# Two of the eight expert passes and the second half's logits computed in the first turn of a recurrent layer, with the weights resident in SBUF and new issue orders

### What does this kernel compute?

```python
# recurrence, for each head, D = 128
def step(S, inputs):
    q_t, k_t, v_t, g_t, b_t = inputs
    S = S * jnp.exp(g_t)[..., None]
    kv = jnp.einsum('bhd,bhdv->bhv', k_t, S)
    delta = b_t[..., None] * (v_t - kv)
    S = S + k_t[..., None] * delta[:, :, None, :]
    o = jnp.einsum('bhd,bhdv->bhv', q_t, S)
    return (S, o)
...
out = _rmsn(out, EPS_NORM) * o_norm_w * jax.nn.sigmoid(gate)
return out.reshape(B, T, H * D) @ Wo.T
...
# mixture of 4 experts, D_MODEL = 128, D_FF = 512
gate_logits = jnp.einsum('bld,de->ble', x, Wg) + bg
idx = jnp.argmax(jax.nn.softmax(gate_logits, axis=-1), axis=-1)
h = jnp.einsum('bld,edf->belf', x, W1) + b1[None, :, None, :]
h = jax.nn.gelu(h, approximate=False)
y = jnp.einsum('belf,efd->beld', h, W2) + b2[None, :, None, :]
onehot = jax.nn.one_hot(idx, N_EXPERTS, dtype=x.dtype)
out = jnp.einsum('beld,ble->bld', y, onehot)
...
x = x + s * g          # g = silu of the mixture's output
```

### What does the change do?

Two of the four experts of the second 512 tokens (units 16 to 23, which are now experts 2 and 3) and the four logit products of these tokens move from LAST to a new list FIRST, which takes the place of the first TURN. All expert weights have SBUF buffers of their own and are loaded once; kst, vs and q2 are no longer shared with them, and the second load in LAST is gone. The comparison of the logits leaves a mask for the last step, and the choice is made in two parts, between experts 3 and 2 in FIRST and the rest in LAST. The lists TURN, FILL and LAST are otherwise new orders of steps.

```diff
-EARLY_EXPERTS = E1
-EARLY_UNITS = EARLY_EXPERTS * F1
-
-NARROW_UNITS = EARLY_UNITS + 2 * F1
+UNITS = GROUPS * E1 * F1
+
+ORDER = tuple((0, n) for n in range(E1)) + ((1, 2), (1, 3), (1, 0), (1, 1))
+
+FILL_UNITS, FIRST_UNITS = E1 * F1, (E1 + 2) * F1
+NARROW_UNITS = FIRST_UNITS + F1
...
 TURN = {
-    "pe": """L1a -C0d -C0s L1b -C1r +Pa -C1d Va H0b -C1s -C2r X1 -C2d L2a -C2s -C3r +Pk G1 -C3d L2b L3a -C3s -C4r
-        -C4d H1c -C4s L3b -C5r X2 -C5d Vb -C5s +Pq -C6r L4a -C6d G2 -C6s L4b -C7r L5a -C7d X3 Pg -Oa
-        -Ob G3 +Pv L5b X4 L6a H4a G4 L6b -Na X5 -Nb G5 +M0 +L0a +M2 +L0b -Wa -Wb X6 Ka Kb G6 +M4""".split(),
-    "act": """-C0d Sv e3 L1 -C1d +Ba +Ue -C2d +Ul X1 -C3d H +Pk Va -C4d L2 +F h4 -C5d L3 +Sk X2 Vb -C6d +Pq L4
-        -C7d +Z X3 Pg -Oa +Sq e5 -Ob +Pv L5 X4 +Q L6a L6b -Na X5 -Nb h6 X6 Ka Kb G6""".split(),
-    "dve": """-C0s -C1r G0 Y0 L0 -C1s -C2r L1 -C2s -C3r +E -C3s G1 -C4r +T01 -C4s +T02 -C5r +T03 L2 Y1 -C5s -C6r
-        L3 -C6s G2 -C7r +T11 Y2 +T12 +T13 L4 +D G3 +Sq Y3 +T21 L5 +T22 G4 +T23 Y4 L6a L6b +Dq -Ra
-        -Rb G5 -Wa Y5 -Wb +M3 Eg +M4 Eq""".split(),
-    "pool": """L1a L1b L2a L2b L3a L3b L4a L4b L5a -Oa -Ob L5b L6a L6b +L0a +L0b +J""".split(),
+    "pe": """L1a -C0d L1b -C0s -C1r +Pa -C1d -C1s H0b -C2r -C2d L2a Va -C2s -C3r X1 -C3d +Pk -C3s L2b G1 L3a -C4r Vb
+        -C4d L3b -C4s H1c X2 -C5r -C5d L4a -C5s +Pq -C6r G2 -C6d L4b -C6s L5a -C7r X3 -C7d Pg -Oa -Ob +Pv G3 L5b
+        X4 L6a G4 L6b X5 -Na -Nb G5 +M0 +M2 +L0a -Wa -Wb +L0b X6 Ka +M4 Kb G6""".split(),
+    "act": """h4 -C0d L1 Sv e3 H -C1d +Ba +Ue -C2d +Ul X1 Va -C3d +Pk L2 +F -C4d X2 L3 -C5d Vb +Pq -C6d +Sk L4 -C7d Pg
+        -Oa +Sq +Z X3 -Ob +Pv L5 X4 e5 L6a X5 L6b -Na -Nb h6 X6 +Q Ka Kb G6""".split(),
+    "dve": """-C0s -C1r G0 L0 L1 -C1s -C2r Y0 -C2s -C3r +E -C3s G1 -C4r +T01 L2 -C4s +T02 -C5r +T03 Y1 -C5s -C6r L3
+        -C6s G2 -C7r +T11 +T12 Y2 +T13 +D +Sq G3 L4 Y3 L5 +T21 G4 Y4 +T22 L6a +T23 L6b +Dq -Ra -Rb G5 Y5 -Wa +M3
+        -Wb +M4 Eg Eq""".split(),
+    "pool": """L1a L1b L2a L2b L3a L3b L4a L4b L5a -Oa L5b L6a -Ob L6b +L0a +L0b +J""".split(),
 }
 FILL = {
-    "pe": """Pa u0 b u1 l0 u2 Pk d0 u3 d1 u4 l1 u5 u6 d2 u7 l2 j5c Pq d3 d4 u8 d5 u9 d6 d7 d8 u10 u11 d9 u12 Pv
-        d10 u13 d11 l3 u14 d12 u15 d13 d14 j14c d15 M0 x L0a H0u M2 L0b M4""".split(),
-    "act": """Ba Ue b Ul v0 v1 v2 m0 Pk v3 v4 e0 m1 F v5 v6 v7 Pq v8 w0 v9 h1 Sk m2 Sq v10 Z v11 Pv w1 Q v12 v13
-        v14 m3 v15 h2 w2 w3 x""".split(),
-    "dve": """E T01 T02 T03 T11 T12 T13 Sq D Dq T21 T22 T23 s0 b x M3 M4""".split(),
-    "pool": """L0a L0b J x""".split(),
+    "pe": """Pa u0 b Pk u1 u2 d0 u3 u4 d1 d2 d3 u5 u6 l0 u7 Pq d4 d5 u8 u9 d6 l1 d7 d8 u10 Pv u11 l2 u12 d9 u13 u14
+        d10 d11 l3 u15 d12 d13 d14 M0 M2 d15 j14c L0a M4 L0b x""".split(),
+    "act": """e0 Ba Ue b v0 v1 v2 v3 Pk v4 Ul w0 v5 v6 v7 Pq m0 v8 v9 Sk Sq F m1 Pv v10 v11 w1 v12 m2 v13 Z w2 v14 m3
+        Q v15 w3 h2 x h1""".split(),
+    "dve": """b T01 T02 T03 E T11 T12 T13 D Sq T21 T22 Dq T23 s0 M3 s1 M4 x""".split(),
+    "pool": """J L0a L0b""".split(),
+}
+FIRST = {
+    "pe": """l4 Va +Pa L1a l5 L1b +Pk Vb L2a l6 l7 L2b H0b X1 u16 L3a u17 L3b G1 u18 +Pq u19 d16 L4a X2 u20 L4b d17
+        d18 L5a G2 L5b +Pv u21 X3 d19 u22 G3 L6a X4 u23 G4 d20 X5 L6b G5 d21 d22 d23 +L0a +M0 +L0b +M2 X6 Pg +M4
+        G6 Ka Kb""".split(),
+    "act": """Sv e3 H Va m4 +Ba m5 +Ue +Ul m6 m7 L1 +Pk v16 L2 Vb X1 v17 v18 +Pq L3 v19 +Sk X2 h6 L4 +F v20 v21 X3 +Pv
+        L5 v22 +Sq X4 w4 +Z X5 L6a h4 L6b +Q v23 w5 X6 Pg G6 x1 Ka Kb""".split(),
+    "dve": """G0 L0 Y0 +E L1 +T01 +T02 +T03 G1 L2 s2 L3 +T11 +T12 Y1 L4 +T13 G2 Y2 +D G3 +T21 L5 Y3 +Sq G4 Y4 L6a L6b
+        +T22 Eq +Dq +T23 G5 +M3 Y5 +M4 s3 Eg""".split(),
+    "pool": """L1a L1b L2a L2b L3a L3b L4a L4b L5a L5b L6a L6b +L0a +L0b +J x""".split(),
 }
 LAST = {
-    "pe": """-C0d H0a -C0s -C1r L1a L1b -C1d -C1s H0b -C2r -C2d X1 H1a -C2s L2a -C3r H1b -C3d H1c -C3s L2b L3a
-        -C4r G1 -C4d Va L3b -C4s X2 -C5r L4a -C5d G2 -C5s L4b -C6r Vb -C6d X3 -C6s L5a z0 L5b -C7r G3 -C7d u16
-        Pg -Oa X4 -Ob G4 -Na u17 d16 -Nb u18 X5 L6a L6b u19 d17 G5 -Wa d18 u20 X6 -Wb Ka u21 Kb d19 u22 G6 d20
-        C0d d21 C0s z1 u23 C1r u24 C1d l4 C1s u25 C2r d22 C2d d23 C2s u26 C3r d24 C3d l5 C3s u27 l6 C4r u28 C4d
-        d25 C4s u29 C5r u30 Oa C5d d26 C5s d27 C6r d28 C6d u31 l7 C6s d29 Sa C7r Na d30 C7d d31 Sb Ob Ia Nb Wa
-        Ib Wb""".split(),
-    "act": """-C0d L1 -C1d -C2d X1 H h7 -C3d L2 Sv -C4d Va y0 X2 L3 -C5d -C6d Vb X3 L4 -C7d Pg -Oa X4 z0 v16 -Ob
-        L5 z1 v17 e8 -Na v18 L6a X5 v19 e9 L6b -Nb v20 Ka v21 X6 Kb w4 G6 v22 C0d v23 C1d v24 C2d v25 w5 m4 v26
-        C3d m5 v27 m6 C4d C5d v28 Oa v29 C6d v30 v31 m7 e10 w6 Na C7d w7 Ob Nb h11 y1""".split(),
-    "dve": """-C0s -C1r G0 -C1s Y0 -C2r L0 -C2s -C3r L1 -C3s -C4r G1 -C4s L2 Y1 -C5r L3 -C5s G2 -C6r Y2 -C6s L4
-        -C7r G3 Y3 G4 Y4 L5 -Ra L6a G5 -Rb Y5 -Wa Eg -Wb L6b Eq C0s C1r C1s C2r C2s C3r C3s C4r C4s C5r C5s C6r
-        z1 ra C6s C7r s1 Ra s2 rb Rb Wa Wb""".split(),
+    "pe": """-C0d H0a -C0s L1a -C1r -C1d L1b -C1s -C2r X1 -C2d L2a -C2s G1 -C3r L2b -C3d -C3s L3a -C4r Va -C4d L3b
+        -C4s u24 -C5r -C5d X2 -C5s L4a -C6r G2 -C6d L4b -C6s Vb -C7r X3 -C7d L5a L5b Pg G3 -Oa -Ob X4 -Na L6a G4
+        L6b X5 -Nb G5 -Wa u25 X6 d24 -Wb Ka G6 Kb u26 C0d C0s d25 C1r d26 z0 C1d C1s u27 C2r u28 C2d C2s u29 C3r
+        d27 C3d C3s u30 C4r d28 C4d z1 Oa C4s u31 C5r d29 C5d d30 C5s d31 C6r C6d C6s Sa C7r Na C7d Ob Sb Nb Ia
+        Wa Ib Wb""".split(),
+    "act": """-C0d h11 H -C1d L1 X1 -C2d y0 -C3d Sv L2 -C4d -C5d L3 X2 Va h7 -C6d Vb -C7d L4 X3 L5 Pg -Oa -Ob X4 v24
+        L6a e10 -Na X5 L6b -Nb v25 X6 Ka G6 Kb C0d v26 C1d v27 C2d C3d w6 v28 v29 C4d v30 v31 C5d Oa z0 w7 C6d
+        e8 C7d Na Ob Nb y1""".split(),
+    "dve": """-C0s -C1r G0 Y0 -C1s L0 -C2r -C2s L1 -C3r -C3s G1 -C4r L2 Y1 -C4s -C5r -C5s -C6r L3 G2 -C6s Y2 -C7r G3
+        L4 Y3 L5 G4 Y4 -Ra G5 Y5 L6a -Rb Eg -Wa -Wb C0s L6b C1r C1s C2r C2s Eq C3r C3s C4r C4s C5r C5s C6r C6s
+        C7r ra Ra rb s4 Rb Wa Wb""".split(),
     "pool": """L1a L1b L2a L2b L3a L3b L4a L4b L5a L5b -Oa -Ob L6a L6b""".split(),
 }
...
+        mid_hid = [half_of(x[:, 1, :], n) for x in (kst, vs) for n in range(2)]
+        hid_late = [half_of(x[:], n) for x in (cv, al) for n in range(2)]
+        late_y = [half_of(ks[:, 0, :], n) for n in range(2)]
...
+        hidden = lambda n: (e_hid if n < FILL_UNITS else mid_hid if n < FIRST_UNITS else hid_late)[n % 4]
         e_b1, e_b2, e_bg = e_vec[:, 0:E1 * F1], e_vec[:, E1 * F1:E1 * (F1 + 1)], e_vec[:, E1 * (F1 + 1):E1 * (F1 + 2)]
-        b_up, b_down, b_logit = (b_l[0], b_l[1], b_g[0]), (b_g[1], b_o[0]), b_o[1]
+        b_ups = (b_l[0], b_l[1], b_g[0])
+        up_bank = lambda n: (b_ups[n % 3] if n < FILL_UNITS or n >= NARROW_UNITS else b_o[0] if n < FIRST_UNITS else b_x[0])
+        b_down = (b_g[1], b_o[0], b_g[1], b_o[0], b_o[1], b_o[1], b_x[1], b_g[1])
+        b_logit = (b_o[1], b_o[0])
         o_last, norm_last = b_o[::-1], (b_g[0], b_l[0])
-        down_late, l_late = (b_x[1], b_x[1], b_g[1], b_x[1]), b_x[0]
...
             for s in FILL[engine]:
                 step(s, 0, 0)
-            steps(0, 0, before=False)
+            for s in FIRST[engine]:
+                if s[0] == "+":
+                    step(s[1:], 1, 1)
+                else:
+                    step(s, 0, 0)
...
-            sp.wait_ge(stat, upto(stat, ITEMS - 1))
-            sp.wait_ge(sqr, upto(sqr, ITEMS - 1))
-            sp.wait_ge(qqd, upto(qqd, ITEMS - 1))
-            for n in range(2):
-                sp.wait_ge(dcopy, upto(dcopy, ITEMS - 2, 3 * n + 1))
-                sp.dma_start(w1_late[n].rearrange("p (e k) -> p e k", k=F1 * P),
-                             e["w1_in"][:, 2 * n:2 * n + 2]).then_inc(late_in, 16)
-                sp.wait_ge(dcopy, upto(dcopy, ITEMS - 2, 2 * n + 3))
-                sp.dma_start(w2_late[n].rearrange("p (e f k) -> p e f k", f=F1, k=P),
-                             e["w2_in"][:, 2 * n:2 * n + 2]).then_inc(late_in, 16)
-            sp.wait_ge(dcopy, upto(dcopy, ITEMS - 2, 6))
-            sp.dma_start(wg_late.rearrange("p (e k) -> p e k", k=P), e["wg_in"]).then_inc(late_in, 16)
...
             def experts(s, n):
-                g, e, f = n // (E1 * F1), n // F1 % E1, n % F1
                 if s == "u":
-                    narrow = EARLY_UNITS <= n < NARROW_UNITS
-                    after(pe, e_gelu, n if narrow else n - 2)
-                    w = unit_late(w1_late, n) if late(n) else chunk(e_w1[:, e], f)
-                    mm(b_x[0][:] if narrow else b_up[n % 3][:], w, xn[:, cols(g)]).then_inc(e_up, 1)
+                    (g, e), f = ORDER[n // F1], n % F1
+                    if n == FILL_UNITS:
+                        pe.wait_ge(e_log, 2 * E1)
+                    after(pe, e_gelu, n if FILL_UNITS <= n < NARROW_UNITS else n - 2)
+                    mm(up_bank(n)[:], chunk(e_w1[:, e], f), xn[:, cols(g)]).then_inc(e_up, 1)
                 if s == "d":
```

(125 more changed lines are left out.)

32 lines of the change are left out of this document (8 added, 24 removed).

### What did one profiled run look like?

One profiled execution on the slowest core, in us unless ns is written; L12 is line 12 of the kernel. 1 busy time (PEld: TensorE's weight loads), 2 busy tenths in 40 slices (PEclk: granted clock), 3 DMA queues, 4 the chain that ended last, 5 costly groups with the idle time before them and its releaser, 6 DMA issues.

```text
span 607.8 us, 21911 instructions; the slowest of 8 cores (586.4 to 607.8 us)
## 1 busy us (share of the span) xinstructions
PE 540.6 (89%) x9535; PEld 349.2 (57%) x9535; DVE 406.1 (67%) x676; ACT 373.6 (61%) x637; POOL 297.6 (49%) x331
## 2 busy tenths in 40 slices
PE   0888879987799999999989989998998998999997
PEld 0343434434467576656657666765765765776553
DVE  6899714475787757677876878877797686324216
ACT  4138767755555664766577577767747764447544
POOL 1000020029759547756785877686678678632000
PEclk9999878886678788899999999999999999579999
DMA  7900000000000000000000000000000002300000
GB/s 224 299 5 2 0 1 1 0 1 2 3 4 2 3 3 4 2 3 2 4 3 3 3 3 4 3 2 4 5 3 2 5 3 72 90 2 1 2 0 36
DMA packets 5376, 12.30 MB, mean 20 GB/s; under 512 B 480, under 2 KB 2592, under 8 KB 4896
## 3 DMA queue, kind: packets, MB, share of 16 engines
q1 hardware_dynamic: 5280, 10.89, 6.0%
HBM read 10.37 MB, written 0.52 MB: 18 GB/s over the span
## 4 chain that ended last, share of the span: by engine, by line
PE 66%; DVE 10%; issue 5%; ACT 5%; POOL 0%; DVEq 0%; SPq 0%; ACTq 0%; POOLq 0%
PE bank L398 49%; PE wide L398 15%; DVE ks L951 2%; PE bank L403 2%; DVE st L1061 1%; DVE aw L934 1%; DVE al L937 1%; ACT at L740 1%; ACT at L808 1%; ACT aw L816 1%; DVE gm L1021 1%; DVE sumt L973 1%; DVE small L976 1%; DVE rt L1054 0%; ACT dl L846 0%
## 5 line engine op out<-in xcount | busy, mean ns | idle before, releaser
L1144 POOL TENSOR_TENSOR kq<-kq,dec 128x512 f32<-128x512 f32 x96 | 113.0, 1177 | 67.9 <-PE bank L398 65.5
L398 PE MATMUL wide<-xn,packs 128*128 128x512 f32 x128 | 73.2, 701 | 4.0 <-SPq L109 2.9
L398 PE MATMUL bank<-kq,ks 128*32 128x32 f32 (+2 forms) x2944 | 67.4, 211 | 4.7 <-POOL ks L1147 4.5
L1147 POOL TENSOR_TENSOR ks<-ks,dec 128x256 f32<-128x256 f32 x96 | 68.8, 717 | 0.0
L398 PEld LDWEIGHTS bank<-kq,ks 128*32 128x32 f32 (+1 forms) x2944 | 55.6, 121 | 22.9 <-issue 8.6
L846 ACT ACTIVATE dl<-bank 128x128 f32<-128x128 f32 x64 | 17.8, 277 | 68.2 <-PE bank L398 68.1
L1144 POOL TENSOR_TENSOR kq<-kq,al 128x512 f32<-128x512 f32 x16 | 24.8, 1549 | 62.1 <-PE bank L398 62.1
L1061 DVE SCALAR_TENSOR_TENSOR st<-st,etot,bank 128x128 f32<-128x128 f32 x48 | 16.4, 342 | 46.4 <-PE bank L398 46.4
L398 PEld LDWEIGHTS bank<-gm,akk 32*32 32x32 f32 (+1 forms) x2432 | 38.4, 116 | 15.7 <-issue 7.7
L398 PE MATMUL bank<-gm,akk 32*32 32x16 f32 (+2 forms) x2432 | 43.8, 190 | 0.3 <-issue 0.3
L398 PEld LDWEIGHTS bank<-xb,gmc 32*32 32x32 f32 (+1 forms) x2304 | 29.9, 115 | 19.9 <-issue 11.3
(11 more groups left out here) (275 smaller groups left out, 1318.5 us busy)
## 6 DMA issues: line engine op xcount, KB each, us to landing
packs<-in_packs SPq DMA_DIRECT2D x1, 2104.0 KB, 18.2
z_wab<-in_wab SPq DMA_DIRECT2D x1, 1152.0 KB, 11.4
kst<-in_w SPq DMA_DIRECT2D x1, 1024.0 KB, 16.2
vs<-in_w SPq DMA_DIRECT2D x1, 1024.0 KB, 16.2
z_x_tok<-in_x SPq DMA_DIRECT2D x2, 256.0 KB, 5.1
z_x_chan<-in_x_t SPq DMA_DIRECT2D x1, 512.0 KB, 8.7
at<-in_w SPq DMA_DIRECT2D x1, 512.0 KB, 4.0
cq<-in_w SPq DMA_DIRECT2D x1, 512.0 KB, 3.9
```

Of the source, the lines that this page charges most:

```text
L398: return nc.tensor.matmul(out, lhsT, rhs, start=start, stop=stop, **tile)
L1144: G.tensor_tensor(x, x, ahead[:, part].unsqueeze(1).unsqueeze(3).to_broadcast([P, 2, n // 2, h]), ALU.mult).then_inc(lup, 1)
L1147: G.tensor_tensor(x, x, each(behind[:, part], h), ALU.mult).then_inc(lup, 1)
```

### How fast was the old version?

| | |
|---|---|
| time of three runs | median 591.66 us (590.39 to 597.66) |
| the profiled execution, slowest core (core 2) | span 607.8 us, granted TensorE clock 0.911 |
| core 1 of the same execution, from which the rows are | span 590.6 us, clock 0.958 |
| die 1 of the same execution, median of its cores | 588.8 us, clock 0.963 |
| busy on core 2: TensorE, VectorE, ScalarE, GpSimd | 540.6, 406.1, 373.6, 297.6 us |
| chain that ended last, core 2, by engine | TensorE 66%, VectorE 10%, ScalarE 5%, issue 5% |

### What did the forecast say?

The prediction took TensorE, never waiting from 540 us on, to set the end, and moved work into a stretch where it waits: 591.7 - 8.5 - 5 + 6 - 4 - 1.5 = 578.7, predicted 578 us, 8 times in 10 between 568 and 588.

### Did it help?

The edit cost 5.9% of the run time.

The changed kernel takes 627.61 us (median of 5 runs, 625.86 to 656.11), against 593.68 us before on the same chip (median of 5, 590.39 to 597.66): 1.059 times as long, interval 1.052 to 1.066. The forecast was 578 us.

The account below looks back on a forecast made before the run.

Parts of the forecast that it names:

- the new issue orders of the six middle turns: Six middle turns: their new orders were held to be worth little, a gain of 1.5 us.
- the forecast's worst case: Tail gives back only 6 us, 17.2 us enter first turn, orders cost 1 us a turn: 605 us; over 2% slower 0.05.
- table changes in the first turn alone: First turn: two more table changes of ScalarE join it, counted within the 6 us more for this turn.
- The rest of the sum: Terms besides the middle turns: 8.5 and 5 us less in the last stage, 6 more in first turn, 4 back.
- a last stage that it took as saturated from 540 us on: Last stage: 20 products of 0.86 us leave; 8.5 us back from the saturated tail, 5 us from the half before.
- bound by the recurrence: Tail: the last item's recurrence might be its limit, so that only 6 us come back; part of the 605 us case.
- The first turn was taken 6 us longer: First turn: 20 products, eight GELUs, six evacuations and two table changes enter, partly filling some 15 us open: 6 us more.
- The fill was taken 4 us shorter: Before the first turn: first item's statistics now stand ahead of the choice among experts and beta: 4 us back.

### Why was the prediction wrong?

**The main cause.** The prediction gave the new issue orders of the six middle turns a gain of 1.5 us. They cost 29.5 us (309.8 to 339.3 us on core 5; 308.4 to 351.0 on the slowest core), and that is the slowdown. With the four lists of the middle turns put back, and all of the moved expert work and resident weights kept, the kernel takes 0.988 of the time before (0.983 to 0.993) and the six turns 310.1 us. With the new lists alone in the kernel before, it takes 1.067 of it. This was the step that failed. It took a reordering of nearly equal work, in turns in which TensorE is busy for 290.7 of 309.8 us, for something that can only shift small gaps; the forecast's worst case allowed 1 us a turn, and it was 5.

**What in the lists costs it.** Mostly the last steps of a turn, between one item's last level and its first recurrence step. Three waits of TensorE are new or longer there: for gam (the operand of M4, the last product of the next item's statistics), for osb (the normed output, the operand of the output product W) and for acc (VectorE's sum of W's result, which frees the bank that the transposes Kb write). The new lists place M4 ahead of Kb and G6, which could run, and W between the halves of the next L0; on ScalarE a table load stands ahead of the first copy of dl, the recurrence's first result. Nothing but the new ends makes the six turns 21.8 us longer (331.9 against 310.1 us). Putting the ends and GpSimd's list back takes the changed kernel's from 339.3 to 322.8 us. The remaining 12.7 us (9.5 by the medians over the cores) stay with the heads, which put every ready recurrence step first and leave out one of three filler products of a turn. They are mostly waiting (9.8 us); the wait for the new state did fall in the changed kernel, from 9.4 to 2.6 us with 2.3 for the first one of an item, but others rose by more. GpSimd's longer idle time ahead of the operands of the levels, 77.6 us in the six turns against 37.9 with the old lists, is no sign of the heads: with the new ends alone it is 63.7 us, and with the ends and GpSimd's list put back 46.2. How the remainder divides between the orders in the heads and the missing filler product was not tried.

**The filler product is not the main cause.** The change says that the lists are new orders; the one of TensorE also left out a product a turn that only keeps the engine busy, 4.2 us in six turns. With the new ends and this product kept the six turns still take 331.9 us at a clock of 0.94; with the old ends and without it they take 322.8 us at 0.98.

**The new orders cost twice.** In the six turns on core 5 TensorE waited 17.5 us more (36.6 against 19.1), and was busy 12.0 us longer for slightly fewer products, because its granted clock stood at 0.50, which is 1.2 GHz, for some 7 to 10 us behind most boundaries of a turn; before, the mean over these turns was 0.99. The waiting is alike on all cores (34.5 to 38.2 us), the busy time is not: on the slowest core it grew by 25.2 us, more than its waiting. One product put ahead of two steps that could run shows it most clearly. In the old lists that edit alone adds 7.0 us of waiting (26.1 against 19.1) and 12.2 us of busy time, 19.2 us in all, about as much as all the new ends. The Trainium skill, in "TensorE: Matmul & The Clock Gate", section "A second HAM failure mode: psum-queue depth-cycling", tells of a kernel in which frequent micro-idle time between groups of matmuls made the clock swing between the two levels. The traces here show the swing, with 0.50 in the window from 300 to 305 us and 1.00 from 310 us on, but not that the waits cause it: with the ends and GpSimd's list put back TensorE waited 28.9 us and the clock was 0.98. The prediction had no term for this.

**One wait is not the cause by itself.** The same product put back behind the two steps in the changed kernel won no time in the six turns (348.0 us on core 5, 336.6 to 348.3 on all, against 338.2 to 351.0): its waits for gam went, and those for acc at the next step rose from 1.5 to 8.0 us. With the table load out as well it was 342.0 to 352.6 us. So the placements at the boundary stand in for each other, and only the whole end undone, with GpSimd's old list, paid.

**The table load.** The prediction counted table changes in the first turn alone, two more. ScalarE loads five in each middle turn instead of four, one of them for a set that had just been loaded. With this load as the only change in the old lists the six turns took 5.3 us more on core 5 (315.4 against 310.1), 2.9 by the medians over the cores. The Trainium skill, in "ScalarE: Activation LUTs", section "What ACT_TABLE_LOAD costs", has about 1283 ns for the load, and the trace agrees with 1283 ns. It adds a drain of about 1380 ns to every change of set; here the next instruction starts 0.01 us behind the load, so the measurement decides for 1.28 us.

**The rest of the sum had the right signs.** The prediction moved 20 products of 0.86 us out of a last stage that it took as saturated from 540 us on, and counted 13.5 us for it; on core 1 TensorE was busy in all of 540 to 580 us and for 6.1 of the 10.6 us behind that. With the old lists of the middle turns the last stage gave back 10.3 us on core 5 (99.1 to 88.8), 12.3 by the medians over the cores; four of its five filler products went too, 3.2 us of busy time, and how much of the gain is theirs was not tried. The tail did not become bound by the recurrence: TensorE was still busy for 18.5 of 20 us in it. In the changed kernel as it is only 6.3 us came back, as the last stage begins with one more of the new boundaries and the clock then stood at 0.50 for 20 us. The first turn was taken 6 us longer and was 11.2 longer on core 5 (45.9 to 57.1; 45.9 to 49.2 before and 57.1 to 58.7 with the old lists kept, over the eight cores; 9.7 by the medians). Of ScalarE's table loads, 11 instead of 3 lie in it, eight more of 1.28 us where the prediction had two. The fill was taken 4 us shorter and was 7.6 shorter. Together the move was forecast to gain 11.5 us and gained 6.6: that the errors of the first turn and the fill nearly cancel is luck.

### What carries over to other kernels?

In a turn where one engine is busy for nine tenths of the time (290.7 of 309.8 us here), a new issue order can be the largest risk of a change and not a detail: price it by the first wait behind which ready work stands, and time it apart from the work that is moved. On an engine that works in order, a step whose operand comes late belongs behind the steps that are ready, and taking away one such wait helps only if the next step's operand isn't just as late. An order that is called a mere reordering is worth a count of its steps: here one filler product a turn was missing. Lists of several engines are one schedule: ScalarE's old end with GpSimd's new list brought ScalarE 23.6 us of waiting in six turns.

### What did the runs show that was not expected?

- The granted clock of TensorE over six turns went from 0.99 or 1.00 to 0.95 on core 5, and the busy time up by 12 us, in kernels in which no wait was longer than 1.4 us (the changed one) or 1.9 us (the one with one product misplaced). The old lists have 19.1 us of waiting and no such fall.
- The amount or length of the waits alone does not settle it: with the ends and GpSimd's list put back TensorE waited 28.9 us, at most 1.6 us at once, at a clock of 0.98, and with the ends new and the heads old 26.8 us, never over 0.9 us, at 0.94. One more table load, 2.8 us of waiting more, left it at 0.99. What exactly makes the clock fall was not measured.
- The new lists in the kernel before lengthened its last stage from 99.1 to 112.3 us on core 5, though that stage's own lists were untouched. It begins with one more boundary of the new lists, and 8.0 of the 13.2 us are busy time, at a mean clock of 0.89 where it was 0.97.
